# Loading the partial sums of a two-pass matmul by half rows into buffers of their own, and the first attention weights later

## The diff under test

In pass 2 the load of a partial sum (256 KB, one group) into `pg_st` is replaced by a load of half a row (512 KB, two groups) into one of two new buffers `pgfc`; both halves of a row are issued ahead of the row's four groups. `g_sum` has no buffers of its own any more and uses those of `pg_st`. The load of `wq_sb` for head 0 moves from the start of the kernel to the start of stage C, and its buffer from the space that lives through stages A to C to that of stage C.

```diff
-    tok_wq0 = sch.op("G", lambda e: e.dma_start(
-        out=wq_sb0[:].rearrange("p (c j) -> p c j", j=384),
-        in_=wqkvT_ap[0].rearrange("(c p) j -> p c j", p=128)),
-        inc=True, sem="wq0")
...
-        g_sum = [sbB(f"g_sum{i}", (128, 512), F32) for i in range(2)]
+        pgfc = [sbB(f"pgfc{i}", (128, T // 2), F32) for i in range(2)]
+        g_sum = pg_st
...
+        tok_gfl = {}
         for fc in range(NFC):
+            for half in range(2):
+                hidx = fc * 2 + half
+                hb2 = hidx % 2
+                pidx = (hidx - 2) // 2 * NTG + ((hidx - 2) % 2) * 2 + 1
+                tok_gfl[(fc, half)] = sch.op("Q",
+                    (lambda fc, half, hb2: lambda e: e.dma_start(
+                        out=pgfc[hb2][:],
+                        in_=gpart_dram[fc, :, half * 1024:(half + 1) * 1024]))(fc, half, hb2),
+                    waits=[tok_p1s[fc * NTG + half * 2 + 1],
+                           tok_p1s.get(fc * NTG + half * 2),
+                           tok_p2v.get(pidx) if hidx >= 2 else None],
+                    inc=True, sem=f"gfl{hb2}")
             for tg in range(NTG):
...
-                tok_gl1 = sch.op("Q",
-                    (lambda fc, tg, bse: lambda e: e.dma_start(
-                        out=pg_st[bse][:],
-                        in_=gpart_dram[fc, :, tg * 512:(tg + 1) * 512]))(fc, tg, bse),
-                    waits=[tok_p1s[gidx], tok_p1s.get(NFC * NTG - 1),
-                           tok_p1s.get(NFC * NTG - 2),
-                           tok_p2v.get(gidx - 2)], inc=True, sem=f"gp{bse}")
...
+                half = tg // 2
+                hb2 = (fc * 2 + half) % 2
                 tok_p2v[gidx] = sch.op("V",
-                    (lambda pbank, bse: lambda e: e.tensor_tensor(
-                        out=g_sum[bse][:], in0=pbank[:], in1=pg_st[bse][:],
-                        op=ALU.add))(pbank, bse),
-                    waits=[tmm_, tok_gl1, tok_gse.get(gidx - 2)], inc=True)
+                    (lambda pbank, bse, hb2, tg: lambda e: e.tensor_tensor(
+                        out=g_sum[bse][:], in0=pbank[:],
+                        in1=pgfc[hb2][:, (tg % 2) * 512:(tg % 2 + 1) * 512],
+                        op=ALU.add))(pbank, bse, hb2, tg),
+                    waits=[tmm_, tok_gfl[(fc, half)], tok_gse.get(gidx - 2),
+                           tok_p1s[NFC * NTG - 1] if gidx < 2 else None,
+                           tok_p1s[NFC * NTG - 2] if gidx < 2 else None], inc=True)
...
-        wq_sb = [wq_sb0, sbC("wq_sb1", (128, NFC * 384), BF16)]
+        wq_sb = [sbC(f"wq_sb{i}", (128, NFC * 384), BF16) for i in range(2)]
...
-        tok_wq[0] = tok_wq0
+        tok_wq[0] = sch.op("G", lambda e: e.dma_start(
+            out=wq_sb[0][:].rearrange("p (c j) -> p c j", j=384),
+            in_=wqkvT_ap[0].rearrange("(c p) j -> p c j", p=128)),
+            waits=tok_ffn_done + [tok_gsd[NH - 1]], inc=True, sem="wq0")
```

More of the change, by code:

```diff
@@ L164, in build_program @@
     xnT = esABC.enter_context(nc.sbuf_tensor("xnT", [128, NFC * T], BF16))
-    wq_sb0 = esABC.enter_context(nc.sbuf_tensor("wq_sb0", [128, NFC * 384], BF16))
     esPN = contextlib.ExitStack()
```

## What the kernel has to compute

```python
xn = _layernorm(x)
# s: per head h of 16
qkv = silu(xn @ w_qkv.T);  q, k, v = split(qkv)
for each block i of 256 tokens:
    o_i = (q_i * q_decay) @ kv + ((q_i @ k_i.T) * diag_decay) @ v_i
    kv  = block_decay * kv + (k_i * k_decay).T @ v_i
s = (sigmoid(xn @ w_gate.T) * norm_w * rms_normalized(o)) @ w_out.T
# g
soft   = sigmoid(pweight) - sigmoid(nweight)            # (2048, 2048, 4)
weight = einsum('oin,n->oi', soft, exps * sigmoid(mask_weight)) * scale
g = silu(xn @ weight.T + bias)
return x + s * g
```

## Baseline

| what | us |
|---|---|
| time before, median of 2 runs (2736.25 to 2740.73) | 2738.49 |
| the profiled execution's own time | 2708.1 |
| span of its slowest core (core 5) | 2706.5 |
| pass 2: issue of its first load, end of its last store | 859.3, 1248.2 |
| busy in the 100 us from 1050: TensorE, VectorE, ScalarE | 53.2, 11.2, 11.6 |
| granted TensorE clock there, share of full speed | 0.60 |
| TensorE's idle time before the first group of stage C | 24.9 |

### One profiled run, no edit

One profiled execution on the slowest core, in us unless ns is written; L12 is line 12 of the kernel. 1 busy time (PEld: TensorE's weight loads), 2 busy tenths in 40 slices (PEclk: granted clock), 3 DMA queues, 4 the chain that ended last, 5 costly groups with the idle time before them and its releaser, 6 DMA issues.

```text
span 2706.5 us, 23645 instructions; the slowest of 8 cores (2675.3 to 2706.5 us)
## 1 busy us (share of the span) xinstructions
PE 1721.6 (64%) x7928; PEld 776.3 (29%) x7928; DVE 1032.6 (38%) x1741; ACT 571.7 (21%) x827; POOL 192.1 (7%) x308
## 2 busy tenths in 40 slices
PE   1114344554598555552788888888888888637887
PEld 1111111222243111110334344434343434313333
DVE  5563666666532111112133333333333333443455
ACT  2233555555500111113211111111111111100000
POOL 0012222223100000000000000000000000011000
PEclk9999677777799666666899999999999999768999
DMA  7238999999733222223122222222222220099455
GB/s 175 104 60 109 160 157 158 159 163 159 120 148 122 66 64 65 64 64 70 24 39 40 39 39 40 39 39 39 39 40 39 39 40 16 8 210 190 156 160 163
DMA packets 188952, 245.37 MB, mean 91 GB/s; under 512 B 76064, under 2 KB 117024, under 8 KB 184736
## 3 DMA queue, kind: packets, MB, share of 16 engines
q0 software_dynamic: 135936, 109.07, 31.0%
q1 hardware_dynamic: 52896, 134.79, 16.0%
HBM read 294.15 MB, written 58.72 MB: 130 GB/s over the span
## 4 chain that ended last, share of the span: by engine, by line
PE 37%; DMA 35%; DVE 12%; issue 7%; ACT 7%; SPq 1%; DVEq 0%; ACTq 0%; POOL 0%; POOLq 0%
PE pfA L630 26%; DMA pnbg<-nwT 16%; DMA pg_st<-gp_scr 9%; DMA xT_fc<-xT 4%; DMA outT<-outb 2%; PE pfA L463 2%; PE pS L463 2%; ACT sq_b L775 2%; DVE sT_b L726 2%; ACT g_st L514 2%; DVE g_sum L509 2%; DMA wout_sb<-woutT 2%; PE pT L662 2%; DVE mneg_c L198 1%; ACT sgn L421 1%
## 5 line engine op out<-in xcount | busy, mean ns | idle before, releaser
L630 PE MATMUL pfA<-xnT,wq_sb 128*128 128x512 bf16 x3072 | 722.4, 390 | 65.9 <-ACT q_dim L646 40.9
L630 PEld LDWEIGHTS pfA<-xnT,wq_sb 128*128 128x128 bf16 x3072 | 299.1, 100 | 424.8 <-issue 105.2
L357 PE MATMUL pfA<-xnT,wg_sb 128*128 128x512 bf16 x512 | 144.0, 451 | 310.1 <-ACT gate_stA L367 247.9
L726 DVE TENSOR_TENSOR sT_b<-pS,decT_all 128x512 bf16<-128x512 f32 x128 | 88.4, 691 | 318.0 <-PE pS L714 318.0
L425 DVE SCALAR_TENSOR_TENSOR Wacc<-sgn,cneg,Wacc 128x1024 f32<-128x1024 bf16 x128 | 164.4, 1284 | 81.0 <-ACT sgn L421 75.0
L783 DVE SCALAR_TENSOR_TENSOR O_st<-pO,csb,gate_h 128x256 bf16<-128x256 f32 x128 | 61.9, 484 | 308.2 <-ACT sq_b L775 297.0
L357 PEld LDWEIGHTS pfA<-xnT,wg_sb 128*128 128x128 bf16 x512 | 56.4, 112 | 397.3 <-issue 358.2
L400 ACT ACTIVATE sgp<-pnbg 128x1024 bf16<-128x1024 bf16 x128 | 135.2, 1056 | 127.1 <-DMA pnbg<-pwT 125.5
L947 PE MATMUL pfA<-O_sb,wout_sb 128*128 128x512 bf16 x512 | 126.6, 406 | 52.7 <-DVE s L955 39.3
L421 ACT ACTIVATE sgn<-pnbg 128x1024 bf16<-128x1024 bf16 x128 | 135.2, 1056 | 97.9 <-DMA pnbg<-nwT 88.8
L498 PE MATMUL pS<-xnT,WffnT 128*128 128x512 bf16 x256 | 100.7, 565 | 85.2 <-DVE g_sum L509 85.2
(11 more groups left out here) (113 smaller groups left out, 1684.8 us busy)
## 6 DMA issues: line engine op xcount, KB each, us to landing
pnbg<-pwT POOLq DMA_DIRECT2D x128, 256.0 KB, 13.7
pnbg<-nwT POOLq DMA_DIRECT2D x128, 256.0 KB, 13.5
wq_sb<-wqkvT POOLq DMA_DIRECT2D x16, 1536.0 KB, 16.7
xtile<-x SPq DMA_DIRECT2D x16, 1024.0 KB, 5.7
gp_scr<-pg_st SPq DMA_DIRECT2D x64, 256.0 KB, 2.5
pg_st<-gp_scr SPq DMA_DIRECT2D x64, 256.0 KB, 3.7
xT_fc<-xT SPq DMA_DIRECT2D x16, 1024.0 KB, 7.0
outT<-outb SPq DMA_DIRECT2D x64, 256.0 KB, 3.6
```

What stands on the lines that cost most here:

```text
L357: r = e.matmul(pbank[:], wg_sb[b][:, fc * HD:(fc + 1) * HD], xnT[:, fc * T + tg * 512: fc * T + tg * 512 + 512], start=(fc == 0), stop=(fc ...
L630: r = e.matmul(pfA[par][:], wq_sb[hb][:, fc * 384 + sel * 128: fc * 384 + (sel + 1) * 128], xnT[:, fc * T + tg * 512: fc * T + tg * 512 + ...
L726: tst = sch.op("V", (lambda h, jp: lambda e: e.tensor_tensor(out=sT_b[:, jp * 512:(jp + 1) * 512], in0=pS[jp][:], in1=decT_all[:, h * 512: ...
```

## A guess before measuring

Pass 2 was taken as bound by a closed load-add-Silu-store loop, nothing saturated: landing 5 to 6 plus tail 5.4, taken as 12 us per four groups, 192 for sixteen rows, gain about 195; predicted 2545 us, range 2510 to 2582.

## Timing with the edit

The edit saved 7.6% of the run time.

The kernel after takes 2521.77 us (median of 11 runs), the kernel before on the same chip 2734.34 us (median of 10): a ratio of 0.9245 with a 95% interval of 0.9206 to 0.9284. In some runs the cores of one die had a lower TensorE clock and took longer; the medians are over all runs, the ratios leave those out. The gain is 206 us (2734.34 x 0.0755), with 196 to 217 by the interval. The profiled execution took 2521.1 us; the span of its slowest core, core 2, is 2519.5 us.

What follows compares the result with a forecast made beforehand.

Steps and rivals of the forecast that it cites:

- late weights: Start of stage three: its first weights load there, 16.7 us, hidden because the first Silu begins only after 49 us of decay tables.
- The landing of half a row: Pass 2: the first of two half-row loads lands in 5 to 6 us, estimated between 3.7 and 7.0.
- strongest way to no gain: Pass 2: halves land one after the other, 14.8 + 5.4 us, weights show; about 2690 us; within 2% given 0.03.
- The tail of a row: Pass 2, behind the first half's landing: add, Silu, 2.45 us wait for a store, two more Silus; some 5.4 us.
- up to 13.1 us for four groups: Pass 2: the most TensorE can ask for four groups at the lower clock, 3.27 us a group.
- calmer start of the kernel: Start of the kernel: it loses a competing transfer, worth at most a few us.

## Afterwards

### Why the prediction was right

**The main cause.** In pass 2 of the feed-forward matmul the load of each group's partial sum stood in the sync engine's queue behind the store of the group before, and that store waited for a Silu, which waited for an add, which waited for the load before: 64 trips round one loop at 6.1 us, 389 us in all, with no engine near its limit (TensorE was busy for 197 us of them, VectorE for 44, ScalarE for 47). The kernel before, two adds with the store and the load between them:

```profile
...
1203.58 0.69 DVE L509 TENSOR_TENSOR g_sum<-pfA,pg_st 128x512 f32<-128x512 f32 x1 [4.95 <-DMA pg_st<-gp_scr]
...
1211.45 0.32 SPq L519 DMA_DIRECT2D g_scr<-g_st  x1
...
1211.86 0.38 SPq L488 DMA_DIRECT2D pg_st<-gp_scr  x1
...
1215.87 0.69 DVE L509 TENSOR_TENSOR g_sum<-pS,pg_st 128x512 f32<-128x512 f32 x1 [5.36 <-DMA pg_st<-gp_scr]
...
```

The two adds use the same buffer. It was free at 1204.27, but its next load went out only at 1211.86, 0.41 us after the store of the group between them, and the add then waited for it; over the pass the median load left 7.3 us after its buffer had become free. The change issues the loads of four groups together, so that there are 16 trips of 11.7 us, 187 us: 202 of the 206 us gained are in this pass. That it is the place in the queue and not the size of the loads, the new buffers or the late weights was shown directly: the kernel before with each load only moved ahead of the store that had held it, still 256 KB each into the same two buffers, took 0.9203 (0.9117 to 0.9289) of the time before; the whole change took 0.9245 (0.9206 to 0.9284).

How the trips round the loop set the length of pass 2, from the trace of one core of each kernel, with the time of the whole kernel against the kernel before:

| pass 2 | times that loads are held behind a store | a trip, us | pass 2, us | ratio (95%) |
|---|---|---|---|---|
| kernel before | 64 | 6.1 | 388.9 | 1 |
| half-row loads, each behind a store | 32 | 7.9 | 252.1 | 0.9541 (0.9428 to 0.9653) |
| both half-row loads ahead of the row (the change) | 16 | 11.7 | 187.0 | 0.9245 (0.9206 to 0.9284) |
| four quarter-row loads ahead of the row | 16 | 10.6 | 169.3 | 0.9251 (0.9133 to 0.937) |
| before, each load placed right behind the add that frees its buffer | none; a buffer's own cycle | 5.07 for two groups | 162.3 | 0.9203 (0.9117 to 0.9289) |

The Trainium skill, DMA: Bandwidth & Descriptors, section "Anatomy of one DMA — SWDGE (gpsimd) path", says that a DMA engine itself does not wait on semaphores; the wait is made by the issuing sequencer before it dispatches. The traces of this kernel's sync queue agree: in the kernel after the next loads are issued at 950.00, right behind the last store of the row, 2.8 us after the last add that freed their buffers, and with the order alone changed a load is issued 0.07 us after the add that frees its buffer.

**The landing of half a row** was put at 5 to 6 us, between the 3.7 us of 256 KB and the 7.0 us of a megabyte. The median was 5.7 us with two in flight, and 4.7 us where the second half was loaded only behind a store, so that one was in flight. The forecast's strongest way to no gain, a landing of 7.4 us and two halves one after the other, did not come: the adds waited for a load once in a row, never for the second half.

**The tail of a row** was put at 5.4 us, for an add, three Silus and the landing of a store that frees the staging buffer. In one row of the kernel after the first half, issued at 938.48, lands 5.59 us later at 944.07, and the next loads are issued at 950.00: 5.9 us. The store took 2.13 us against the 2.45 assumed, and the chain goes through the second store and the fourth Silu instead of the first store and two Silus behind it. The work in the chain is 4.9 us; about 1 us is hand-overs between engines and the issue of the last store, for which the forecast had 0.1. So the tail was put 0.5 us too short. This row took 11.5 us, the sixteen rows 11.7 on average, where 12 were forecast.

**TensorE** was allowed up to 13.1 us for four groups, the price at the clock of the kernel before. It never asked for that: most runs of 16 matmuls (two groups) took 3.6 us, the slowest row of 32 took 9.8 us (933.67 to 943.46), and the granted clock over the pass went from 0.64 to 0.87. Read at the old clock, TensorE would have looked like the next bound.

**The late weights** were held to be hidden behind the 49 us in which ScalarE fills the decay tables. Shown: the first Silu of stage C starts 49.3 us after pass 2 before and after, and with this part alone the kernel took 0.999 (0.9956 to 1.0023) of the time before. The few microseconds allowed for a calmer start of the kernel were not found either: on core 5 the first gate matmul starts at 238.5 us before and at 239.9 us after, and by core it moved from about 2 us earlier (core 0) to 3.9 us later (core 2).

**The sum.** Forecast were 195 us of gain; 202 us came out of pass 2 by the traces and 206 us (196 to 217) by the times. The mechanism held at every step, and the row was taken 0.3 us too dear, 5 us over sixteen rows. That it came so near is partly luck: 5 to 6 us of landing and 5.4 of tail add up to 10.4 to 11.4 us, not to the 11 to 12 that the forecast wrote, and by that sum the pass would take 166 to 182 us, less than the 187 measured. Taking 12 made up for the tail that was too short. The 4 us between 202 and 206 lie inside the interval.

### What to carry to other kernels

In a queue that issues in order, as the sync engine's did here, a load waits for the producers of every store ahead of it; when a double-buffered stage takes a landing plus all its engines' latencies for each step, look at what stands in the queue in front of the load before making transfers larger. Moving the issue of a load to the place where its buffer becomes free gave here what larger buffers gave, with no SBUF spent (0.9203 against 0.9245). A preload may be given up for space when its consumer is held by something longer: see which wait ends last there.

### What the runs showed of the hardware that was not expected

The granted clock of TensorE rose as its supply got steadier, with the same matmuls; the figures 0.64, 0.87 and 0.98 are means of its two levels, 1.2 and 2.4 GHz (0.5 and 1). The stretch of pass 2 in the kernel before, then after, then with the order alone changed (length, busy of PE, PEld, DVE, ACT, POOL, granted clock, DMA share, GB/s):

```profile
859.00:1248.00 389.00, 197.43 (x508) 60.36 (x505) 44.28 (x64) 47.47 (x65) 0.00 (x0) 0.64 0.27 65
```

```profile
867.00:1055.00 188.00, 129.09 (x512) 52.88 (x512) 41.70 (x67) 44.82 (x65) 0.00 (x0) 0.87 0.48 137
```

```profile
866.00:1021.00 155.00, 115.58 (x495) 45.10 (x492) 43.57 (x63) 46.50 (x64) 0.00 (x0) 0.98 0.61 159
```

Before, TensorE stood idle for some 2.7 us in front of a group on average, and a median matmul took 631 ns; after, it idled about once in a row, and the median was 379 ns. About 68 us of matmul time disappeared on an engine that was not the bottleneck.

With one load in flight, the median landing was 3.5 to 3.8 us for 256 KB (kernel before, by core) and 3.9 to 4.7 us for 512 KB (each half behind a store), and 3.7 to 4.0 us for 256 KB loads of which two overlap (order alone changed). On one and the same core doubling the bytes added 0.3 to 1.1 us, so by these figures most of the landing of a 256 KB load does not grow with its bytes (an estimate).
